# Attention and router block on eight cores: probabilities in two homes by head, and another order of work around the last two heads

## The chip, the cores and the metric

The kernel runs on the 8 cores of one Trainium2 chip, the same program on each core with other data. The time is the device time of the slowest core in microseconds (us). The median of three runs of the kernel before is 239.22 us (238.09 to 240.81). All cores are independent: there is no exchange between them.

## The reference

Two sequences of 1024 tokens with 256 channels go through one block with adaptive modulation:

```python
mod = (silu(c) @ wmod).reshape(2, 6, 1, -1)            # sa, ca, ga, sb, cb, gb
h = layernorm(x) * (1 + ca) + sa
x = x + ga * attention(h)                              # 16 heads of 128, rotary, causal softmax
h = layernorm(x) * (1 + cb) + sb
x = x + gb * ffn(h)                                    # dense + shared low rank + 2 of 6 low-rank experts

def attention(x):
    q, k, v = x @ Wq + bq, x @ Wk + bk, x @ Wv + bv    # per head, q scaled and both q, k rotated
    sim = where(causal, -max, q @ k.T)
    return softmax(sim) @ v @ Wo + bo
```

Everything is float32. Each core owns 256 queries of one sequence, spread evenly over it, and computes all 16 heads for them.

## The kernel before, in words

Each float32 operand of a product is split into a high and a low part, and a product is three passes: high by high, low by high, high by low (`PASSES`). ScalarE makes the high part (functions that end in `_hi`), VectorE or GpSimd makes the low one by a subtraction (`_lo`).

Per head h, the work is this. TensorE computes `keys` (two halves of 512 tokens, "first" and "second" keys) and `queries` into three banks of PSUM (`work`, given out in turn by the list in `work_order`, L54). VectorE adds the bias and multiplies by the rotation tables (`keys_rotate`, `queries_rotate`); SyncE's queue copies the halves of the partitions crosswise (`swap`, L322); GpSimd adds the two parts of the keys (`add_keys`, L257), VectorE those of the queries. ScalarE's `keys_hi` (L733) and `queries_hi` (L739), GpSimd's `lo_keys` (L262) and VectorE's `queries_lo` make the operands of `score` (L451). The 256 own queries are two tiles: tile 1 sees 1024 keys (six matmuls), tile 0 sees 512 (three).

VectorE's `maximum` (L946) adds the mask, writes the scores to `probs` in SBUF and takes the row maxima; ScalarE's `exponential` (L712) works on `probs` in place. `merge_tiles` copies three corners of tile 0 into unused places of tile 1, so that nine blocks of 128 suffice; ScalarE does it for heads 0 to 13, VectorE for heads 14 and 15. TensorE's `turn_probs` (L468) transposes the nine blocks in three groups i = 0, 1, 2; the groups go to the two `turned` banks in turn, but (14, 2) has a bank of `work`. ScalarE's `probs_hi` and VectorE's `probs_lo` bring them to SBUF. `gather` (L493) multiplies tokens by the probabilities of a pair of heads (48 matmuls, two banks; first blocks 3 and 4, then the rest), `values` (L511) applies the weights of the values per head, `project` (L529) the output weights, and VectorE's `accumulate` adds the result to `y`. After the last head come the second normalisation, the router and the feed-forward part.

Every engine has its own queue, in an order written out by hand: the loop over `STEPS` for heads 0 to 13 and straight code for heads 14 and 15 (TensorE from L614, ScalarE from L841, VectorE from L1136, GpSimd from L1326). An engine executes its queue in order; between engines there are counting semaphores. Three of them matter here:

- `t_ready`: `maximum` of head h waits until the last transpose of head h - 1 is through, since both heads use the same `probs` (L950).
- `pt_lo` counts the groups whose low parts are taken. `turn_probs(h, 0)` waits for all three of head h - 1, `turn_probs(h, 1)` for two (L472, L476). Group (14, 2) has another semaphore, so VectorE counts it by hand once it and group (14, 1) are done:

```python
dve.wait_ge(work_freed, freed("t2", h))          # L1147
dve.wait_ge(pt_lo, turn_count(h, 1))
nc.vector.sem_inc(pt_lo, 1)
```

- `work_freed` and `work_ready` count the uses of the `work` banks in the order of `work_order`; `values` of heads 12 and 13 also wait until both gathers of their pair are split (`gathered_lo`).

In the step of head 13, the scores of head 14 stand between the two halves of the gather of heads 12 and 13 (L610). ScalarE's part of that step ends with `probs_hi(13, 2)`, `queries_hi(14)`, `queries_hi(15)`, `keys_hi(14, 1)`; then it splits the weights of the values. GpSimd's part is `lo_keys(14, 0)`, `lo_keys(14, 1)`, two `add_keys` and two `lo_keys` of head 15, a `split_lo`, and `scale_output`, which ScalarE's `split_hi` of the output weights waits for. The notation (14, 2) below means head 14, group 2; (15, 1) of scores, maxima and exponentials means head 15, tile 1.

Of the kernel before, what the change touches and what calls it, by code (L numbers as in the profile page):

```python
# [8 lines left out]
ALU = mybir.AluOpType  # L9
# [44 lines left out]
def work_order():  # L54

    uses = []
    for h in STEPS:
        pair_done = h >= 2
        if h % 2 == 0:
            uses += [("k0", h + 2)] + [("o", h - 2)] * pair_done + [("q", h + 2), ("k1", h + 2)] + [("o", h - 1)] * pair_done  # L60
        else:
            uses += [("y", h - 3)] * pair_done + [("k0", h + 2), ("q", h + 2)]
            if h in GATE_HEADS:
                uses += [("gate", GATE_HEADS.index(h))]
            uses += [("y", h - 2)] * pair_done + [("k1", h + 2)]
            if h >= 0:
                uses += [("g0", h // 2), ("g1", h // 2)]
    h = HEADS
    uses += [("t2", h - 2), ("o", h - 4), ("o", h - 3), ("y", h - 4), ("y", h - 3), ("g0", h // 2 - 1), ("g1", h // 2 - 1)]
    uses += [("o", h - 2), ("o", h - 1), ("bias", 0), ("y", h - 2), ("y", h - 1)]  # L70
    return {use: n for n, use in enumerate(uses)}


def build(nc, dram, out):
    with ExitStack() as ctx:
# [24 lines left out]
        swapped_q = sb("swapped_q", [P, 2, OWN])  # L100
        kT = hi_lo("kT", [P, 2, N])
        qT = hi_lo("qT", [P, 2, OWN])
        probs = sb("probs", [P, sum(TILE_KEYS)])
        neg_max = sb("neg_max", [P, 2, QT])
        row_sum = sb("row_sum", [P, 2, QT])
        inv_sum = sb("inv_sum", [P, 4, QT])
# [24 lines left out]


        x_sb = swapped[:].rearrange("p a c n -> p (a c n)").rearrange("p (t c) -> p t c", c=DIM)
        wmod = [probs[:, 0:KC * CH].rearrange("p (k n) -> p k n", k=KC), wmod_late[:, 0], wmod_late[:, 1]]

        late = turn[:].rearrange("p a b c n -> p (a b c n)")
        late_at = [0]
# [85 lines left out]
        def pt_place(x, h, i):  # L223
            return pT[x][:, h % 2, TURN_SLOTS[i], :]

        def prob_tile(t):
            return probs[:, PROB_AT[t]:PROB_AT[t] + TILE_KEYS[t]]

        def k_turned(g, c):
            return turn[:, g, c, 0, :]  # L230
# [135 lines left out]
        def _(pe):  # L366
# [101 lines left out]
            def turn_probs(h, i):  # L468
                if i == 0:
                    pe.wait_ge(exp_done, nth(h, 1))  # L470
                    if h >= 1:
                        pe.wait_ge(pt_lo, turn_count(h - 1, 2))  # L472
                elif i == 1:
                    pe.wait_ge(exp_done, QT * (h + 1))
                    if h >= 1:
                        pe.wait_ge(pt_lo, turn_count(h - 1, 1))  # L476
                else:
                    pe.wait_ge(merged, h + 1)
                    if h == HEADS - 2:
                        claim("t2", h)  # L480
                    else:
                        pe.wait_ge(pt_lo, turn_count(h, 0))
                if h == 0 and i < 2:
                    pe.wait_ge(htok_ok, JB)
                out_ps = turn_bank(h, i)
                for n, (t, j) in enumerate(TURNS[i]):
                    at = PROB_AT[t] + j * P
                    mm = nc.tensor.transpose(out_ps[:, n * P:(n + 1) * P], probs[:, at:at + P], ident[:, :])  # L488
                    if n == 0 and (h, i) == (HEADS - 2, 2):
                        mm.then_inc(work_ready, 1)  # L490
                mm.then_inc(t_ready, 1)
# [120 lines left out]
                            score(h + 1, 0)  # L612

            h = HEADS - 2  # L614
            turn_probs(h, 0)
            turn_probs(h, 1)
            score(h + 1, 1)
            turn_probs(h, 2)
            score(h + 1, 0)
            values(h - 2)  # L620
            values(h - 1)
            turn_probs(h + 1, 0)
            project(h - 2)
            turn_probs(h + 1, 1)
# [44 lines left out]
        def _(act):  # L669
# [42 lines left out]
            def exponential(h, t):  # L712
                act.wait_ge(max_done, nth(h, t))
                if h >= 2:
                    act.wait_ge(inv_done, h - 1)
                nc.scalar.activation(prob_tile(t), prob_tile(t), ACT.Exp, bias=neg_max[:, h % 2, t:t + 1], scale=-1.0,  # L716
                                     accum_out=row_sum[:, h % 2, t:t + 1]).then_inc(exp_done, 1)

            def merge_tiles(h):

                act.wait_ge(exp_done, QT * (h + 1))
                for g in range(MERGED):
                    rows = slice(g * OWN_IN_BLOCK, (g + 1) * OWN_IN_BLOCK)
                    last = nc.scalar.activation(prob_tile(1)[rows, (JB - MERGED + g) * P:N],
                                                prob_tile(0)[rows, g * P:MERGED * P], ACT.Copy)
                last.then_inc(merged, 1)

            def probs_hi(h, i):
# [47 lines left out]
            for h in STEPS:  # L776
# [12 lines left out]
                elif h % 2 == 0 and h >= 2:  # L789

                    for c in range(CHUNKS):
                        keys_hi(h + 1, c)
                    exponential(h, 1)
                    values_hi(h - 2)
                    exponential(h, 0)
                    probs_hi(h, 0)
                    split_hi(*splits.pop(0))
                    probs_hi(h, 1)
                    merge_tiles(h)
                    values_hi(h - 1)  # L800
                    probs_hi(h, 2)
                elif h == 0:
                    exponential(h, 0)
                    keys_hi(h + 1, 0)
                    exponential(h, 1)
                    queries_hi(h + 1)
                    probs_hi(h, 0)
                    merge_tiles(h)
                    probs_hi(h, 1)
                    keys_hi(h + 1, 1)  # L810
                    probs_hi(h, 2)
                elif h == 1:
                    exponential(h, 1)
                    exponential(h, 0)
                    split_hi("q", 2)
                    probs_hi(h, 0)
                    merge_tiles(h)
                    probs_hi(h, 1)
                    keys_hi(h + 1, 0)
                    probs_hi(h, 2)  # L820
                    queries_hi(h + 1)
                    queries_hi(h + 2)
                    keys_hi(h + 1, 1)
                elif h >= 1:
                    exponential(h, 1)
                    exponential(h, 0)
                    probs_hi(h, 0)
                    keys_hi(h + 1, 0)
                    probs_hi(h, 1)
                    merge_tiles(h)  # L830
                    probs_hi(h, 2)
                    queries_hi(h + 1)
                    queries_hi(h + 2)
                    keys_hi(h + 1, 1)
                for n, pair in splits:
                    if (n, pair) != ("q", 2):
                        split_hi(n, pair)
# [6 lines left out]
            exponential(h, 1)  # L844
            keys_hi(h + 1, 1)
            exponential(h, 0)
            gathered_hi(h // 2 - 1, 1)
            for i in range(len(TURNS)):
                probs_hi(h, i)
            split_hi("o", h // 2 - 1)  # L850
            values_hi(h - 2)
            exponential(h + 1, 1)
            exponential(h + 1, 0)
            values_hi(h - 1)
            probs_hi(h + 1, 0)
            probs_hi(h + 1, 1)
            split_hi("v", h // 2)
# [33 lines left out]
        def _(dve):  # L891
# [54 lines left out]
            def maximum(h, t):  # L946

                dve.wait_ge(s_ready, nth(h, t))
                if h >= 1:
                    dve.wait_ge(t_ready, turn_count(h - 1, 2))  # L950
                nc.vector.tensor_tensor_reduce(out=prob_tile(t), in0=scores[t][:, :],  # L951
                                               in1=mask[:, PROB_AT[t]:PROB_AT[t] + TILE_KEYS[t]], scale=-1.0,
                                               scalar=BIG, op0=ALU.add, op1=ALU.min,
                                               accum_out=neg_max[:, h % 2, t:t + 1]).then_inc(max_done, 1)
# [24 lines left out]
            def merge_tiles(h):  # L979

                dve.wait_ge(exp_done, QT * (h + 1))
                for g in range(MERGED):
                    rows = slice(g * OWN_IN_BLOCK, (g + 1) * OWN_IN_BLOCK)
                    last = nc.vector.tensor_reduce(prob_tile(1)[rows, (JB - MERGED + g) * P:N],
                                                   prob_tile(0)[rows, g * P:MERGED * P].unsqueeze(2), AX.X, ALU.max)
                last.then_inc(merged, 1)

            def gathered_lo(p, k):
# [148 lines left out]
            maximum(h, 1)  # L1137
            gathered_lo(h // 2 - 1, 0)
            maximum(h, 0)
            merge_tiles(h)  # L1140
            gathered_lo(h // 2 - 1, 1)
            probs_lo(h, 0)
            maximum(h + 1, 1)
            probs_lo(h, 2)
            maximum(h + 1, 0)
            probs_lo(h, 1)
            dve.wait_ge(work_freed, freed("t2", h))  # L1147
            dve.wait_ge(pt_lo, turn_count(h, 1))
            nc.vector.sem_inc(pt_lo, 1)
            values_lo(h - 2)  # L1150
            inverse(h)
            merge_tiles(h + 1)
            values_lo(h - 1)
            probs_lo(h + 1, 0)
            probs_lo(h + 1, 1)
            accumulate(h - 2)
# [241 lines left out]
```

## Time and profile before

| | |
|---|---|
| time, median of three runs | 239.22 us (238.09 to 240.81) |
| the profiled execution's own time | 238.28 us |
| its span, slowest core (core 4) | 236.5 us |
| spans of the eight cores | 232.9 to 236.5 us |
| TensorE busy | 218.9 us (93%) |
| VectorE, ScalarE, GpSimd busy | 171.7 (73%), 144.9 (61%), 151.2 (64%) us |
| chain that ended last, by engine | TensorE 69%, VectorE 8%, ScalarE 6%, GpSimd 6%, DMA 4% |

A busy share is the mean over stages that have different limits. The chain is the series of instructions and waits that leads back from the last instruction of the slowest core. Times of a view count from the first instruction of that core. Durations overlap a little: a matmul's row runs until its result lands, while the next one starts before. A row of a window gives its ends, its length, the busy time of TensorE's matmuls, its weight loads, VectorE, ScalarE and GpSimd (each with its number of instructions), then the granted TensorE clock as a share of full speed, the DMA share and GB/s. PE is TensorE, DVE VectorE, ACT ScalarE, POOL GpSimd; xN at the end of a row is a number of instructions that the row groups.

### The profile page before, as it was taken

The numbers are of one execution on the slowest core, as the hardware profiler recorded it, in microseconds if no ns is written. First come the engines' busy times: TensorE is split into PE (matmuls) and PEld (weight loads), VectorE is DVE, ScalarE is ACT, GpSimd is POOL, SyncE is SP. The second block draws the span as 40 slices with busy tenths as digits, with TensorE's granted clock in tenths as the row PEclk, the third lists the DMA queues.
The fourth block names the chain that finished last, engine by engine and source line by source line (L and its number), as shares of the span: only waits on it lengthen the run. The fifth ranks groups of instructions, "written<-read, shape, count | busy, mean of one in ns | idle before, by whom it ended". The sixth has DMA issues, their size and how long they took to land.

```text
span 236.5 us, 4040 instructions; the slowest of 8 cores (232.9 to 236.5 us)
## 1 busy us (share of the span) xinstructions
PE 218.9 (93%) x1292; PEld 189.8 (80%) x1292; DVE 171.7 (73%) x348; ACT 144.9 (61%) x307; POOL 151.2 (64%) x140
## 2 busy tenths in 40 slices
PE   6598988899999999999999899999999999979983
PEld 4576866698889888988897778987998897869871
DVE  2588878956797679667957788588848885792673
ACT  5365886945874588358816874587458545762450
POOL 2040384769980999199927998699469826887000
PEclk9679999999999999999999999999999999999999
DMA  6983376746454426443582252415311521110001
GB/s 143 303 279 100 80 156 176 158 99 147 105 155 104 124 69 153 112 92 71 102 242 80 55 145 69 133 44 157 69 44 46 155 69 46 44 47 0 3 1 44
DMA packets 22901, 24.98 MB, mean 106 GB/s; under 512 B 3952, under 2 KB 17760, under 8 KB 22880
## 3 DMA queue, kind: packets, MB, share of 16 engines
q1 hardware_dynamic: 22736, 24.72, 41.3%
q8 instruction: 11, 0.18, 0.4%
q14 instruction: 10, 0.08, 0.2%
q10 hardware_dynamic: 144, 0.00, 0.0%
HBM read 13.96 MB, written 0.26 MB: 60 GB/s over the span
## 4 chain that ended last, share of the span: by engine, by line
PE 69%; DVE 8%; ACT 6%; POOL 6%; issue 4%; DMA 4%; SPq 1%; DVEq 0%; ACTq 0%; POOLq 0%
PE work L506 22%; PE work L433 15%; PE scores L464 11%; PE turned L488 5%; PE work L535 5%; PE work L524 4%; DMA probs<-in_L_wmod 3%; ACT probs L716 2%; POOL turn L260 2%; POOL kT_lo L265 2%; PE work L446 2%; DVE turn L962 2%; PE work L388 1%; ACT kT_hi L737 1%; DMA swapped<-turn 1%
## 5 line engine op out<-in xcount | busy, mean ns | idle before, releaser
L265 POOL TENSOR_TENSOR kT_lo<-turn,kT_hi 128x512 fp32r<-128x512 f32 x30 | 38.5, 1296 | 38.9 <-ACT kT_hi L737 38.5
L260 POOL TENSOR_TENSOR turn<-turn,swapped 128x512 f32<-128x512 f32 x31 | 39.7, 1291 | 10.4 <-DMA swapped<-turn 10.3
L962 DVE SCALAR_TENSOR_TENSOR turn<-work,bk_t,rot_k 128x1024 f32<-128x1024 f32 x32 | 40.9, 1279 | 2.2 <-PE work L433 2.2
L506 PE MATMUL work<-pT_hi,h_tok_lo 128*128 128x512 f32 (+7 forms) x128 | 40.4, 315 | 0.0
L506 PE MATMUL work<-pT_hi,h_tok_hi 128*128 128x512 f32 (+7 forms) x128 | 40.3, 315 | 0.0
L506 PE MATMUL work<-pT_lo,h_tok_hi 128*128 128x512 f32 (+7 forms) x128 | 40.3, 315 | 0.0
L716 ACT ACTIVATE probs<-probs,neg_max 128x512 f32<-128x512 f32 (+1 forms) x32 | 29.8, 933 | 12.6 <-DVE neg_max L951 12.6
L951 DVE CUSTOM_DVE_ANT_0 probs<-scores,mask_t 128x512 f32<-128x512 f32 (+1 forms) x32 | 29.6, 954 | 9.2 <-PE scores L464 8.5
L976 DVE TENSOR_TENSOR pT_lo<-turned,pT_hi 128x384 fp32r<-128x384 f32 x47 | 25.7, 551 | 6.3 <-ACT pT_hi L730 6.3
L730 ACT ACTIVATE pT_hi<-turned 128x384 fp32r<-128x384 f32 x47 | 22.9, 490 | 9.0 <-PE turned L488 8.7
L488 PE MATMUL turned<-ident_t,probs 128*128 128x128 f32 x141 | 23.6, 279 | 3.7 <-DVE pT_lo L976 1.5
L506 PEld LDWEIGHTS work<-pT_hi,h_tok_hi 128*128 128x128 f32 x128 | 24.2, 189 | 1.4 <-issue 0.2
L506 PEld LDWEIGHTS work<-pT_lo,h_tok_hi 128*128 128x128 f32 x128 | 24.3, 189 | 1.1
L506 PEld LDWEIGHTS work<-pT_hi,h_tok_lo 128*128 128x128 f32 x128 | 24.2, 189 | 1.0
L737 ACT ACTIVATE kT_hi<-turn 128x512 fp32r<-128x512 f32 x32 | 19.9, 626 | 6.6 <-POOL turn L260 6.4
L990 DVE TENSOR_TENSOR gT_lo<-work,gT_hi 128x512 fp32r<-128x512 f32 x15 | 10.3, 690 | 18.1 <-ACT gT_hi L747 18.0
L488 PEld LDWEIGHTS turned<-ident_t,probs 128*128 128x128 f32 x141 | 16.0, 140 | 8.5 <-ACT probs L716 4.5
L433 PE MATMUL work<-hT_hi,wk_hi 128*128 128x512 f32 x64 | 20.7, 405 | 0.0
L464 PE MATMUL scores<-kT_hi,qT_hi 128*128 128x512 f32 x48 | 20.4, 425 | 0.3 <-ACT h_tok_lo L709 0.3
L433 PE MATMUL work<-hT_lo,wk_hi 128*128 128x512 f32 x64 | 20.1, 393 | 0.6 <-DVE hT_lo L924 0.6
L433 PE MATMUL work<-hT_hi,wk_lo 128*128 128x512 f32 x64 | 19.9, 392 | 0.0
L743 ACT ACTIVATE qT_hi<-turn_q 128x256 fp32r<-128x256 f32 x16 | 6.7, 416 | 21.6 <-DVE turn_q L1004 21.6
(172 smaller groups left out, 517.7 us busy)
## 6 DMA issues: line engine op xcount, KB each, us to landing
swapped<-turn SPq DMA_DIRECT2D x64, 128.0 KB, 2.3
wk_raw<-in_L_attn_Wk SPq DMA_DIRECT2D x8, 256.0 KB, 3.8
wq_raw<-in_L_attn_Wq SPq DMA_DIRECT2D x8, 256.0 KB, 4.7
swapped_q<-turn_q SPq DMA_DIRECT2D x32, 64.0 KB, 2.0
wv_raw<-in_L_attn_Wv SPq DMA_DIRECT2D x8, 256.0 KB, 3.3
wo_raw<-in_L_attn_Wo SPq DMA_DIRECT2D x8, 256.0 KB, 4.2
swapped<-in_x SPq DMA_DIRECT2D x4, 256.0 KB, 5.2
rot_k<-in_rot_k SPq DMA_DIRECT2D x2, 512.0 KB, 7.5
```

The lines of the kernel that those rows point to most:

```text
L260: engine.tensor_tensor(k_turned(h % 2, c), k_turned(h % 2, c), swapped[:, h % 2, c, :], ALU.add).then_inc(k_added, 1)
L265: engine.tensor_tensor(kT[1][:, h % 2, at], k_turned(h % 2, c), kT[0][:, h % 2, at], ALU.subtract).then_inc(k_lo, 1)
L433: mm = nc.tensor.matmul(out_ps[:, :], weight_at("k", x, h, kc, slice(e * DH, (e + 1) * DH)), hT[z][:, kc, c * CH:(c + 1) * CH], start=n == ...
L464: mm = nc.tensor.matmul(scores[t][:, c * CH:(c + 1) * CH], qT[x][:, h % 2, t * P:(t + 1) * P], kT[z][:, h % 2, c * CH:(c + 1) * CH], start ...
L488: mm = nc.tensor.transpose(out_ps[:, n * P:(n + 1) * P], probs[:, at:at + P], ident[:, :])
L506: mm = nc.tensor.matmul(out_ps[:, :, late:to], h_tok[x][:, j, k * P:(k + 1) * P], seen, start=j == GATHER_FIRST[0] and n == 0, stop=j == G ...
L716: nc.scalar.activation(prob_tile(t), prob_tile(t), ACT.Exp, bias=neg_max[:, h % 2, t:t + 1], scale=-1.0, accum_out=row_sum[:, h % 2, t:t + ...
L730: nc.scalar.activation(pt_place(0, h, i), turn_bank(h, i).rearrange("p (j x) -> p j x", x=P), ACT.Copy).then_inc(pt_hi, 1)
L737: nc.scalar.activation(kT[0][:, h % 2, c * CH:(c + 1) * CH], k_turned(h % 2, c), ACT.Copy).then_inc(k_hi, 1)
L951: nc.vector.tensor_tensor_reduce(out=prob_tile(t), in0=scores[t][:, :], in1=mask[:, PROB_AT[t]:PROB_AT[t] + TILE_KEYS[t]], scale=-1.0, sca ...
L962: nc.vector.scalar_tensor_tensor(out=turn[:, h % 2, c], in0=src, scalar=bk[:, h:h + 1], in1=rot_k[:, :, c * CH:(c + 1) * CH], op0=ALU.add, ...
L976: nc.vector.tensor_tensor(pt_place(1, h, i), turn_bank(h, i).rearrange("p (j x) -> p j x", x=P), pt_place(0, h, i), ALU.subtract).then_inc ...
```

## The change

`probs` gets a second copy, and head h uses copy h % 2 (`prob_tile(h, t)`); `maximum` of head h then waits for the last transpose of head h - 2. TensorE's order for heads 14 and 15 puts both score tiles of head 15 ahead of transposes of head 14, and group (14, 2) behind `values` of heads 12 and 13; the list of banks follows. In the step of head 13, ScalarE does `keys_hi(14, 1)` ahead of the two `queries_hi`. The corner copies of head 14 go from VectorE to ScalarE. ScalarE's and VectorE's orders for heads 14 and 15 are changed to suit. The places where only `probs` or `prob_tile` gets its new index are left out below.

```diff
-    uses += [("t2", h - 2), ("o", h - 4), ("o", h - 3), ("y", h - 4), ("y", h - 3), ("g0", h // 2 - 1), ("g1", h // 2 - 1)]
+    uses += [("o", h - 4), ("o", h - 3), ("t2", h - 2), ("y", h - 4), ("y", h - 3), ("g0", h // 2 - 1), ("g1", h // 2 - 1)]
...
-        probs = sb("probs", [P, sum(TILE_KEYS)])
+        probs = sb("probs", [P, 2, sum(TILE_KEYS)])
...
-        def prob_tile(t):
-            return probs[:, PROB_AT[t]:PROB_AT[t] + TILE_KEYS[t]]
+        def prob_tile(h, t):
+            return probs[:, h % 2, PROB_AT[t]:PROB_AT[t] + TILE_KEYS[t]]
...
             h = HEADS - 2
+            score(h + 1, 1)
             turn_probs(h, 0)
+            score(h + 1, 0)
             turn_probs(h, 1)
-            score(h + 1, 1)
-            turn_probs(h, 2)
-            score(h + 1, 0)
             values(h - 2)
             values(h - 1)
+            turn_probs(h, 2)
             turn_probs(h + 1, 0)
             project(h - 2)
...
                     probs_hi(h, 2)
+                    if h == HEADS - 3:
+                        keys_hi(h + 1, 1)
                     queries_hi(h + 1)
                     queries_hi(h + 2)
-                    keys_hi(h + 1, 1)
+                    if h < HEADS - 3:
+                        keys_hi(h + 1, 1)
...
             exponential(h, 1)
             keys_hi(h + 1, 1)
             exponential(h, 0)
+            merge_tiles(h)
             gathered_hi(h // 2 - 1, 1)
-            for i in range(len(TURNS)):
-                probs_hi(h, i)
+            probs_hi(h, 0)
+            exponential(h + 1, 1)
             split_hi("o", h // 2 - 1)
+            probs_hi(h, 1)
             values_hi(h - 2)
-            exponential(h + 1, 1)
             exponential(h + 1, 0)
             values_hi(h - 1)
+            probs_hi(h, 2)
             probs_hi(h + 1, 0)
...
-                if h >= 1:
-                    dve.wait_ge(t_ready, turn_count(h - 1, 2))
+                if h >= 2:
+                    dve.wait_ge(t_ready, turn_count(h - 2, 2))
...
             maximum(h, 1)
             gathered_lo(h // 2 - 1, 0)
             maximum(h, 0)
-            merge_tiles(h)
+            maximum(h + 1, 1)
             gathered_lo(h // 2 - 1, 1)
             probs_lo(h, 0)
-            maximum(h + 1, 1)
-            probs_lo(h, 2)
             maximum(h + 1, 0)
             probs_lo(h, 1)
+            values_lo(h - 2)
+            values_lo(h - 1)
+            inverse(h)
+            probs_lo(h, 2)
             dve.wait_ge(work_freed, freed("t2", h))
             dve.wait_ge(pt_lo, turn_count(h, 1))
             nc.vector.sem_inc(pt_lo, 1)
-            values_lo(h - 2)
-            inverse(h)
             merge_tiles(h + 1)
-            values_lo(h - 1)
             probs_lo(h + 1, 0)
```

## Rows read from the trace of the kernel before

**Rows 1.** Chain that ended last, prices of TensorE's groups: start us, us, what.

```profile
182.98 0.72 PE work L524 x6
183.70 0.33 PE turned L488 x3
184.03 2.09 PE scores L464 x9
...
189.70 0.71 PE work L535 x6
```

**Rows 2.** The same chain, where it leaves TensorE near the end.

```profile
197.04 1.28 POOL kT_lo L265
...
206.71 1.94 ACT probs L716 x4
```

**Rows 3.** Timeline of TensorE: start us, us, what, [idle before <-releaser].

```profile
196.57 0.48 PE L464 MATMUL scores<-kT_hi,qT_hi 128*128 128x512 f32 x1
...
198.38 0.50 PE L464 MATMUL scores<-kT_lo,qT_hi 128*128 128x512 f32 x1 [0.41 <-POOL kT_lo L265]
...
199.41 0.31 PE L506 MATMUL work<-pT_hi,h_tok_hi 128*128 128x320 f32 x1
...
201.93 0.55 PE L488 MATMUL turned<-ident_t,probs 128*128 128x128 f32 x3
...
208.09 0.52 PE L488 MATMUL turned<-ident_t,probs 128*128 128x128 f32 x3 [0.98 <-DVEq L1149]
...
209.39 0.49 PE L488 MATMUL turned<-ident_t,probs 128*128 128x128 f32 x3
...
211.56 0.48 PE L506 MATMUL work<-pT_hi,h_tok_hi 128*128 128x512 f32 x1
```

**Rows 4.** Windows: busy time of each engine in the stretch of the change.

```profile
196.57:211.56 14.99, 12.72 (x80) 10.66 (x80) 11.25 (x26) 10.64 (x23) 12.87 (x11) 1.00 0.14 39
```

**Rows 5.** Timeline of VectorE.

```profile
198.91 1.22 DVE L951 CUSTOM_DVE_ANT_0 probs<-scores,mask_t 128x1024 f32<-128x1024 f32 x1 [2.01 <-PE scores L464]
...
200.06 0.69 DVE L990 TENSOR_TENSOR gT_lo<-work,gT_hi 128x512 fp32r<-128x512 f32 x1
...
207.35 0.55 DVE L976 TENSOR_TENSOR pT_lo<-turned,pT_hi 128x384 fp32r<-128x384 f32 x1
...
211.23 1.88 DVE L1026 SCALAR_TENSOR_TENSOR y<-work,inv_sum,y 128x256 f32<-128x256 f32 x4
```

**Rows 6.** Timeline of ScalarE.

```profile
190.12 1.25 ACT L724 ACTIVATE probs<-probs 32x384 f32<-32x384 f32 x3
...
196.35 0.61 ACT L737 ACTIVATE kT_hi<-turn 128x512 fp32r<-128x512 f32 x1
...
200.18 1.15 ACT L716 ACTIVATE probs<-probs,neg_max 128x1024 f32<-128x1024 f32 x1
...
201.33 0.61 ACT L737 ACTIVATE kT_hi<-turn 128x512 fp32r<-128x512 f32 x1
201.85 0.71 ACT L716 ACTIVATE probs<-probs,neg_max 128x512 f32<-128x512 f32 x1
...
203.03 0.85 ACT L730 ACTIVATE pT_hi<-turned 128x384 fp32r<-128x384 f32 x2
...
205.83 0.63 ACT L689 ACTIVATE wo_hi<-wo_raw 128x512 fp32r<-128x512 f32 x1 [0.33 <-POOL wo_raw L1259]
206.43 0.38 ACT L756 ACTIVATE oT_hi<-work 128x256 fp32r<-128x256 f32 x1
```

**Rows 7.** Timelines of TensorE and windows at the start: core 4, then core 6.

```profile
8.49 0.77 PE L388 MATMUL work<-c_silu,probs 128*128 128x1 f32 x3 [3.09 <-DMA probs<-in_L_wmod]
...
8.50:13.70 5.20, 5.20 (x25) 5.20 (x26) 3.31 (x14) 0.82 (x2) 1.88 (x2) 0.50 1.02 299
...
8.10 1.20 PE L388 MATMUL work<-c_silu,probs 128*128 128x1 f32 x5 [2.05 <-DMA probs<-in_L_wmod]
...
8.50:13.70 5.20, 5.20 (x25) 5.11 (x26) 2.64 (x12) 1.18 (x3) 0.70 (x1) 1.00 0.90 178
```

More of the change, by code:

```diff
@@ L133, in build @@
         x_sb = swapped[:].rearrange("p a c n -> p (a c n)").rearrange("p (t c) -> p t c", c=DIM)
-        wmod = [probs[:, 0:KC * CH].rearrange("p (k n) -> p k n", k=KC), wmod_late[:, 0], wmod_late[:, 1]]
+        wmod = [probs[:, 0, 0:KC * CH].rearrange("p (k n) -> p k n", k=KC), wmod_late[:, 0], wmod_late[:, 1]]
         late = turn[:].rearrange("p a b c n -> p (a b c n)")
@@ L487, in turn_probs @@
                     at = PROB_AT[t] + j * P
-                    mm = nc.tensor.transpose(out_ps[:, n * P:(n + 1) * P], probs[:, at:at + P], ident[:, :])
+                    mm = nc.tensor.transpose(out_ps[:, n * P:(n + 1) * P], probs[:, h % 2, at:at + P], ident[:, :])
                     if n == 0 and (h, i) == (HEADS - 2, 2):
@@ L715, in exponential @@
                     act.wait_ge(inv_done, h - 1)
-                nc.scalar.activation(prob_tile(t), prob_tile(t), ACT.Exp, bias=neg_max[:, h % 2, t:t + 1], scale=-1.0,
+                nc.scalar.activation(prob_tile(h, t), prob_tile(h, t), ACT.Exp, bias=neg_max[:, h % 2, t:t + 1], scale=-1.0,
                                      accum_out=row_sum[:, h % 2, t:t + 1]).then_inc(exp_done, 1)
@@ L723, in merge_tiles @@
                     rows = slice(g * OWN_IN_BLOCK, (g + 1) * OWN_IN_BLOCK)
-                    last = nc.scalar.activation(prob_tile(1)[rows, (JB - MERGED + g) * P:N],
-                                                prob_tile(0)[rows, g * P:MERGED * P], ACT.Copy)
+                    last = nc.scalar.activation(prob_tile(h, 1)[rows, (JB - MERGED + g) * P:N],
+                                                prob_tile(h, 0)[rows, g * P:MERGED * P], ACT.Copy)
                 last.then_inc(merged, 1)
@@ L948, in maximum @@
                 dve.wait_ge(s_ready, nth(h, t))
-                if h >= 1:
-                    dve.wait_ge(t_ready, turn_count(h - 1, 2))
-                nc.vector.tensor_tensor_reduce(out=prob_tile(t), in0=scores[t][:, :],
+                if h >= 2:
+                    dve.wait_ge(t_ready, turn_count(h - 2, 2))
+                nc.vector.tensor_tensor_reduce(out=prob_tile(h, t), in0=scores[t][:, :],
                                                in1=mask[:, PROB_AT[t]:PROB_AT[t] + TILE_KEYS[t]], scale=-1.0,
@@ L983, in merge_tiles @@
                     rows = slice(g * OWN_IN_BLOCK, (g + 1) * OWN_IN_BLOCK)
-                    last = nc.vector.tensor_reduce(prob_tile(1)[rows, (JB - MERGED + g) * P:N],
-                                                   prob_tile(0)[rows, g * P:MERGED * P].unsqueeze(2), AX.X, ALU.max)
+                    last = nc.vector.tensor_reduce(prob_tile(h, 1)[rows, (JB - MERGED + g) * P:N],
+                                                   prob_tile(h, 0)[rows, g * P:MERGED * P].unsqueeze(2), AX.X, ALU.max)
                 last.then_inc(merged, 1)
```

## The prediction

> **What bounds the kernel now.** I read the chain of waits first, then TensorE's own timeline over the stretch the change touches, then VectorE's and ScalarE's timelines in that stretch. For most of the run the chain is TensorE's own work, back to back; [rows 1] gives the price of each kind of group there: values 0.72 us, three transposes 0.33, nine score matmuls 2.09 (0.23 each), a projection 0.71. Near the end, from the scores of head 14 to the last gather, the chain leaves TensorE and runs over GpSimd and ScalarE [rows 2]. In [rows 3] the reader is to see where TensorE stands still: 0.41 us in score(14, 1) for the low half of the keys, and 0.98 us before turn_probs(15, 0), which waits for VectorE's hand-made count. [Rows 4] bounds what can be won: of the 14.99 us from score(14, 1) to the last gather TensorE is busy 12.72, so 2.27 us is all that a better order could give, 0.95% of 239.22.
>
> Heads 0 to 13 stay as they are. There, score(h, 1) follows turn_probs(h - 1, 2) in TensorE's own queue, so the wait that `maximum` loses was met whenever its scores were ready. The second home can matter for head 15 alone.
>
> **Second keys ahead of queries.** Before, keys_hi(14, 1) starts at 196.35 on ScalarE [rows 6], behind two queries_hi; GpSimd's low half of it takes 1.28 from 197.04 [rows 2]; score(14, 1) waits for that. Moved ahead, it needs only the sum that GpSimd made in the step before, and runs while ScalarE waited for queries. The queries are put back by nothing, since their own sums come later. The nine matmuls from 196.57 to 199.41 took 2.84 instead of about 2.1 [rows 3, 1]: **0.7 us removed**. The maxima of head 14 and its first exponential move from 198.91 and 200.18 to 198.2 and 199.5 [rows 5, 6]; the last gather before the end stage finishes at 201.2 instead of 201.93 [rows 3].
>
> **Head 15's scores first.** TensorE now comes to score(15, 1) at 201.2. Its second half needs keys_hi(15, 1), which stands on ScalarE behind exponential(14, 1): 1.15 later (200.18 to 201.33) plus 0.61 [rows 6], so 201.3; GpSimd's low half adds 0.08 (196.35 + 0.61 to 197.04) and 1.28: 202.6. Five of the six matmuls are through by then; the last waits about 0.2 and ends at 203.15 (0.50, as after the wait in [rows 3]). maximum(15, 1) starts at once; from a maximum's start to its exponential is 1.27 (198.91 to 200.18 [rows 5, 6]), so exponential(15, 1) starts at **204.45 instead of 206.71** [rows 2]. GpSimd's scale_output, which held ScalarE for 0.33 at 205.83 before [rows 6], moves up with its low keys by 0.7 and is done at 205.1.
>
> **Copies by ScalarE.** merge_tiles(14) costs 1.25 there (head 13's at 190.12 [rows 6]) and as much less on VectorE. It is hidden: the exponentials of head 14 end at 202.0, the copies at 203.2, gathered_hi and probs_hi(14, 0) at 204.2, and max(15, 1) is not there before 204.4. With that cover gone (scores more than 0.2 earlier) the copies would be on the path. On VectorE gathered_lo(6, 1) is now behind maximum(15, 1): 204.33 + 0.69 [rows 5]; values(12) waits for it until 205.2, but ScalarE comes for the result only at 206.6, by the next sum. Twice 0.72 and the transposes turn_probs(14, 2) follow, all done by 207.2.
>
> **The new queue.** What decides is the order on ScalarE behind exponential(15, 1). From 204.45: the exponential 1.15, split_hi of the output weights 0.60 (205.83 to 206.43), probs_hi(14, 1) 0.36 (two take 0.85, one 0.49), values_hi(12) 0.28 (206.43 to 206.71), exponential(15, 0) 0.71, values_hi(13) 0.28, probs_hi(14, 2) 0.49 [rows 6, 2]. Sum 3.87: 208.3. VectorE's probs_lo(14, 2), now the last of the three, takes 0.55 and 0.03 to start: 208.9. Its count releases turn_probs(15, 0) 0.19 later (207.35 + 0.55 to 208.09 [rows 5, 3]): 209.1, **1.0 us later than before**. The wait on the shared bank is unchanged in kind: what was probs_lo(14, 1) at 207.9 is now probs_lo(14, 2) at 208.9, and everything of head 15 is queued behind it on TensorE.
>
> **Part of that comes back.** From turn_probs(15, 0) to turn_probs(15, 1) is 1.30 [rows 3]: 210.4. project(13), which before came at 210.5 because values_lo(13) was late, now finds it ready and follows at once. But the gather needs probs_lo(15, 1): transposes 0.49, ScalarE 0.49, VectorE 0.55 and starts of about 0.15 in all after 210.4, so 212.1, where TensorE itself would be free at 211.7. Before, it began at 211.56 [rows 3]. Net **+0.5 us**. Behind it VectorE's four accumulations (1.88 [rows 5]) and the last probs_lo move with the gather, and all the rest keeps its order.
>
> **What the trace doesn't show.** Odd heads' probabilities lie at new addresses, and what is allocated behind them moves. The nearest rows are ScalarE's copies of keys, which have two homes already: 0.61 for head 14 and 0.61 for head 15 [rows 6]. I take nothing, and 0.1 either way over the stage. The slots on ScalarE I bound by 0.1 below, and by the 0.4 us by which the queue could be held up again at split_hi, as in [rows 6], above: +0.2 to +0.9.
>
> One thing speaks against the change more strongly. TensorE would now stand idle from 207.2 to 209.1, 1.9 us, its longest wait since the start. In the start of this run, core 4 idled 3.09 us and was granted 0.50 of its clock, 1.2 GHz, in the 5.2 us that follow; core 6 idled 2.05 us and was granted 1.00 [rows 7]. The Trainium skill, page "TensorE: Matmul & The Clock Gate", section "What's actually happening", says that the throttled clock is the default and activity releases it; by that rule the work behind such a pause would run at the lower clock. Core 4's 0.50 agrees, core 6's pause is the one closer in length and went unpunished.
>
> **Rivals.** *The gain reaches the end (chance 0.20).* If ScalarE's order costs less than I add up, because exponential(15, 1) starts 2.26 earlier, the 0.7 of the keys arrives at the gather: -0.7, 238.5. For it: GpSimd's and ScalarE's waits in the old chain [rows 2] all move up. Against it: seven instructions now stand between that exponential and the count that TensorE waits for. *The clock falls (0.06).* Price: 5.2 us at half the clock lose 2.6; with +0.5, +3.1: 242.3, slower. It decides once the pause nears the 3.09 us of core 4; 2.05 us did not do it. *The head 15 order does nothing (in the forecast's width).* In before, maximum(15, 1) needed turn_probs(14, 2), only just ahead of it, so the second home alone frees next to nothing.
>
> **Numbers.** Forecast, chance 0.70: 238.28 of the profiled execution + 0.5 = 238.8; that execution lies 0.94 under the median shown, so in its terms 239.22 + 0.5 = 239.7. Runs of before spread from 238.09 to 240.81, and I allow 0.9 either way for a median. Low: 238.5 of the faster rival less 0.3, 238.2; high: 239.22 + 0.9 + 0.9, 241.0. Left out are the clock and the edges. One per cent, 2.4 us, is about what can be told from no change. Faster than that is more than the 2.27 us of [rows 4] and would need luck: 0.05. Slower by that: the clock and chance, 0.08. Within: 0.87.
>
> **What would show it.** Right: no wait for low keys in score(14, 1); exponential(15, 1) near 204.5; turn_probs(15, 0) near 209.1 after about 1.9 us of idling, released by VectorE's count; project(13) without its wait; the gather 0.5 later; granted clock 1.00 throughout. Wrong: the count coming before 208.1, or a clock under 1.00 behind the pause; or a change in heads 0 to 13, whose distances should not move.

## The result: the order costs about what was summed, and the clock costs as much again and more

The changed kernel takes 240.68 us (median of 20 runs), the kernel before 239.41 (20 runs); the ratio is 1.0054, with a 95% interval of 1.0033 to 1.0075, or about 1.3 us slower. A second series of 12 runs gave 1.0032 (1.0006 to 1.0057), about 0.8 us. Ratios leave out the few executions in which half of the chip was slowed or that lie over 1.5% above the fastest, two of the changed kernel's 20 here. The forecast was 0.5 us slower. The time lies within 1% and inside the range, but the size in the first series is more than double, and the step that made the difference is the one on TensorE's clock.

### The profile after

First the order. TensorE's timeline of the slowest core (core 3; start us, us, engine line, what, and in brackets the idle time ahead with what ended it):

```profile
196.19 0.48 PE L464 MATMUL scores<-kT_hi,qT_hi 128*128 128x512 f32 x1
...
202.29 0.51 PE L464 MATMUL scores<-kT_lo,qT_hi 128*128 128x512 f32 x1
...
204.82 0.36 PE L524 MATMUL work<-gT_hi,wv_hi 128*128 128x256 f32 x1 [0.67 <-DVE gT_lo L995]
...
206.32 0.49 PE L488 MATMUL work<-ident_t,probs 128*128 128x128 f32 x3
208.70 0.52 PE L488 MATMUL turned<-ident_t,probs 128*128 128x128 f32 x3 [1.89 <-DVEq L1156]
...
209.77 0.49 PE L488 MATMUL turned<-ident_t,probs 128*128 128x128 f32 x3
210.02 0.46 PE L535 MATMUL work<-wo_hi,oT_hi 128*128 128x256 f32 x1
...
211.35 0.84 PE L488 MATMUL turned<-ident_t,probs 128*128 128x128 f32 x3
211.84 0.78 PE L506 MATMUL work<-pT_hi,h_tok_hi 128*128 128x512 f32 x1
```

On this core score(14, 1) starts at 196.19, 0.38 earlier than in [rows 3], which is another core of another execution; I count from there. The wait of 0.41 for low keys in score(14, 1) is gone. turn_probs(15, 0) is at 208.70, 12.51 after the start, against 208.09 - 196.57 = 11.52 in [rows 3]: 0.99 later, behind 1.89 us of idling that ends with VectorE's count. Then look at the rows behind it: a projection's first matmul takes 0.46 at 210.02, three transposes 0.84 (before 0.49) and a gather matmul of 512 columns 0.78 (0.48 at 211.56 in [rows 3]). The array runs at half speed there, though not at once: on this core the transposes at 208.70 and 209.77 still take 0.52 and 0.49, while on cores 2, 4 and 7 the first transposes behind the pause already take 0.79 to 0.86. ScalarE's timeline of the same core shows the queue that holds the count back:

```profile
199.11 1.15 ACT L716 ACTIVATE probs<-probs,neg_max 128x1024 f32<-128x1024 f32 x1 [0.80 <-DVE neg_max L956]
...
204.10 1.15 ACT L716 ACTIVATE probs<-probs,neg_max 128x1024 f32<-128x1024 f32 x1 [0.21 <-DVE neg_max L956]
...
205.25 0.61 ACT L689 ACTIVATE wo_hi<-wo_raw 128x512 fp32r<-128x512 f32 x1
...
206.40 0.72 ACT L716 ACTIVATE probs<-probs,neg_max 128x512 f32<-128x512 f32 x1
...
207.37 0.49 ACT L730 ACTIVATE pT_hi<-work 128x384 fp32r<-128x384 f32 x1
```

exponential(15, 1) starts at 204.10, 7.91 after score(14, 1), and probs_hi(14, 2) ends at 207.86, 3.76 later, with the weights, two copies, a transposed group and exponential(15, 0) in between.

The granted clock in windows of that core, from the pause on (ends, length, busy time of TensorE, its weight loads, VectorE, ScalarE and GpSimd, then the clock, DMA share and GB/s):

```profile
206.50:208.70 2.20, 0.31 (x3) 0.10 (x2) 1.67 (x6) 1.37 (x5) 2.12 (x3) 1.00 0.00 0
208.70:211.00 2.30, 2.30 (x17) 2.30 (x18) 1.91 (x5) 1.19 (x3) 0.93 (x1) 0.81 0.40 114
211.00:212.00 1.00, 1.00 (x7) 1.00 (x7) 1.00 (x3) 0.31 (x1) 0.61 (x1) 0.50 0.08 16
212.00:213.00 1.00, 1.00 (x4) 0.81 (x4) 0.87 (x3) 0.49 (x1) 1.00 (x2) 0.50 0.00 0
213.00:214.00 1.00, 1.00 (x7) 0.86 (x6) 0.71 (x3) 0.06 (x1) 0.91 (x1) 0.73 0.00 0
```

Core 0 had the same pause and kept its clock; its timeline of TensorE and its window:

```profile
209.13 0.52 PE L488 MATMUL turned<-ident_t,probs 128*128 128x128 f32 x3 [1.88 <-DVEq L1156]
...
210.20 0.49 PE L488 MATMUL turned<-ident_t,probs 128*128 128x128 f32 x3
...
211.23 0.49 PE L488 MATMUL turned<-ident_t,probs 128*128 128x128 f32 x3
211.96 0.47 PE L506 MATMUL work<-pT_hi,h_tok_hi 128*128 128x512 f32 x1 [0.23 <-DVE pT_lo L981]
```

```profile
208.70:211.00 2.30, 1.87 (x17) 1.90 (x18) 1.98 (x5) 0.77 (x2) 1.30 (x2) 1.00 0.38 88
211.00:212.00 1.00, 0.77 (x8) 0.56 (x6) 0.75 (x2) 0.98 (x3) 0.19 (x1) 1.00 0.21 70
```

On core 0 the waits are those of the forecast: none ahead of project(13), and one of 0.23 for probs_lo(15, 1) before the gather. turn_probs(15, 1) is 1.07 behind turn_probs(15, 0), where 1.30 was summed. Cores 0, 1 and 6 look like this. Cores 2, 3, 4, 5 and 7 fell to 0.50.

Since the stage starts up to 5.1 us earlier on one core than on another of the same execution, and its own length does not vary so, all that follows is told in distances: from the first matmul of score(14, 1) to the first one of turn_probs(15, 0), of the gather of heads 14 and 15, and of values(14), each worked out as a difference of two starts in TensorE's timeline. On cores at full clock they agree within 0.06 us among the eight cores of a kernel.

| kernel | turn (15, 0) | idle before it | gather | values(14) | cores that fell | ratio (95% interval) |
|---|---|---|---|---|---|---|
| before | 11.52 | 0.98 | 14.99 | 22.30 | 0 of 8 | 1 |
| changed | 12.51 | 1.89 | 15.34 | 22.72; fallen 23.72 to 23.91 | 5 of 8 | 1.0054 (1.0033 to 1.0075) |
| changed, second series | 12.51 | 1.89 | 15.34 | 22.72; fallen 23.70 to 23.79 | 4 of 8 | 1.0032 (1.0006 to 1.0057) |
| e1_warm_pause | 12.51 | 0.16 | 15.34 | 22.71 | 0 of 8 | 1.0007 (0.9982 to 1.0032) |
| e5_one_dummy | 12.51 | 1.45 | 15.33 | 22.71 | 0 of 8 | one execution |
| e8_keys_late | 13.21 | 1.89 | 16.04 | 23.42; fallen 24.56 | 1 of 8 | one execution |
| e2_own_bank | 10.46 | none | 14.91 | 22.28 | 0 of 8 | 1.0026 (0.9995 to 1.0056) |
| e6_exp_later | 12.06 | 1.44 | 14.89 | 22.26 | 0 of 8 | 0.9998 (0.9962 to 1.0033) |
| e7_both | 10.46 | none | 14.45 | 21.83 | 0 of 8 | 0.9984 (0.9947 to 1.0021) |
| e9_copies_scalar | 10.46 | none | 14.43 | 21.81 | 0 of 8 | 1.0002 (0.9973 to 1.0031) |
| e4_homes_only | 11.43 | 0.90 | 14.99 | 22.29 | 0 of 8 | 1.0015 (0.9990 to 1.0040) |
| e3_keys_only | 10.83 | 0.98 | 14.31 | 21.62 | 0 of 8 | 0.9975 (0.9950 to 1.0000) |
| e10_keys_again | 10.83 | 0.98 | 14.31 | 21.62 | 0 of 8 | 0.9972 (0.9946 to 0.9998) |

"Fell" is a granted clock under 1.00 between 12 and 17 us after the start of the stage; the distances are those of cores that kept theirs, where "fallen" doesn't stand with them. From values(14) to the end the kernel before takes 17.57 us in the mean of the eight cores, the changed one 17.59: all that was lost was lost ahead of values(14).

### The profile page after: what moved, and what is told of

Its sections match the earlier page's. It is cut to its first block and busy times, and to the rows that moved or that the text cites. A ratio compares the mean times of both kernels' runs of the same rounds, so it can differ in the third digit from the quotient of the medians.

```text
span 237.5 us, 4038 instructions; the slowest of 8 cores (235.7 to 237.5 us)
## 1 busy us (share of the span) xinstructions
PE 220.7 (93%) x1292; PEld 191.4 (81%) x1292; DVE 171.9 (72%) x345; ACT 146.6 (62%) x310; POOL 151.4 (64%) x140
```

## The experiments

Theory A: the new order costs about 0.4 us, and the clock that falls behind the pause costs another 1.0 or more on the cores that it hits; the slowest core sets the time, so a few fallen cores are enough. Theory B: the clock only goes along; the loss beyond 0.5 us is from the order or from the second home.

### Keeping TensorE busy in the pause

```diff
             turn_probs(h, 2)
+            pe.wait_ge(max_done, nth(h + 1, 1))
+            keep_warm(scores[1], 4)
             turn_probs(h + 1, 0)
```

> The changed kernel with four idle matmuls of 256 columns on the scores bank between turn_probs(14, 2) and turn_probs(15, 0), in the pause of 1.89 us; nothing else moves. Theory A (the new order costs about 0.4 us, and the half clock that five of eight cores fall to behind the pause costs another 1.0 on those cores): granted clock 1.00 on all cores from 206 to 220 us, turn_probs(15, 0) as late as in the changed kernel, ratio to before 1.001 to 1.003. Theory B (the clock only goes along with it; the loss beyond 0.5 us comes from the order itself or the second home): clock mended or not, ratio stays at 1.005.

TensorE's timeline and the window of its core 3:

```profile
205.59 1.89 PE L369 MATMUL scores<-ones 128*128 128x256 f32 x8
207.64 0.52 PE L488 MATMUL turned<-ident_t,probs 128*128 128x128 f32 x3 [0.16 <-DVEq L1158]
```

```profile
206.50:212.00 5.50, 5.12 (x34) 4.30 (x33) 4.80 (x12) 2.30 (x5) 3.67 (x4) 1.00 0.17 51
```

The idle time is 0.16 instead of 1.89, turn_probs(15, 0) comes no sooner (12.51), and all eight cores keep 1.00 and reach values(14) at 22.71. The ratio falls from 1.0054 to 1.0007, a little under the 1.001 to 1.003 of Theory A, which its interval covers; the 1.005 of Theory B lies outside it. Over the runs compared and all their cores the mean granted clock is 0.987, as in the kernel before run beside it (0.987), against 0.980 and 0.983 in the two series of the changed kernel; the mean span is 0.36 us above that of before (236.24 against 235.88), against 0.80 in the second series of the change (236.70 against 235.90). So Theory A holds: the order is worth +0.4, the clock the rest. The dummies compute nothing that is used and bring the turn no sooner; what they change is the clock. Against the second series alone the two intervals overlap, and there it is the eight equal distances that carry the verdict.

With one call instead of four:

```diff
+            pe.wait_ge(max_done, nth(h + 1, 1))
+            keep_warm(scores[1], 1)
```

> The changed kernel with one idle matmul call (two rows of 256 columns, 0.46 us) at the start of the pause instead of four, so that about 1.4 us of idling stays. Theory A with the clock tied to the length of the idle time: between the changed kernel (1.89 us idle, five of eight cores at half clock) and the kernel before (0.98 us, none): fewer than five cores fall, none or one or two. Theory B (any wait at this place does it): five or more. Distances on a core that keeps its clock: from score(14, 1) to the gather 15.34 us, to values(14) 22.7, as in the changed kernel.

```profile
206.47 0.60 PE L369 MATMUL scores<-ones 128*128 128x256 f32 x2
208.52 0.52 PE L488 MATMUL turned<-ident_t,probs 128*128 128x128 f32 x3 [1.45 <-DVEq L1158]
```

With 1.45 us of idling left no core fell. It is one execution, but e6_exp_later below leaves 1.44 us in another order, and none of its eight cores fell either; over all runs compared, its mean granted clock is 0.986, against 0.987 in the kernel before run beside it. Theory A had allowed none to two, Theory B asked for five or more, which did not come.

### One part at a time

The early keys alone, on the kernel before:

```diff
                     probs_hi(h, 2)
+                    if h == HEADS - 3:
+                        keys_hi(h + 1, 1)
                     queries_hi(h + 1)
                     queries_hi(h + 2)
-                    keys_hi(h + 1, 1)
+                    if h < HEADS - 3:
+                        keys_hi(h + 1, 1)
```

> The kernel before with one part of the change alone: keys_hi(14, 1) ahead of the two queries_hi. Working of the prediction: the wait of 0.41 us in score(14, 1) goes, everything behind it up to the gather moves by 0.7 us, since GpSimd's chain to scale_output moves as well: ratio 0.997, the pause before turn_probs(15, 0) stays 0.98, clock 1.00. Rival: the 0.7 us ends in ScalarE's or VectorE's queue and the gather begins where it began: ratio 1.000.

> The kernel before with the early second keys of head 14 alone, a second time, for a closer interval beside the run with the copies on ScalarE. Distance from score(14, 1) to values(14) 21.62 as measured, against 22.31: ratio 0.997, interval clear of 1.000. If the 0.69 us were lost behind the stage, ratio 1.000.

TensorE's timeline of core 3 in the first of the two, the rows with a wait:

```profile
200.36 0.55 PE L488 MATMUL turned<-ident_t,probs 128*128 128x128 f32 x3 [0.26 <-ACT probs L716]
...
205.74 0.52 PE L488 MATMUL turned<-ident_t,probs 128*128 128x128 f32 x3 [0.98 <-DVEq L1152]
...
208.18 0.36 PE L535 MATMUL work<-wo_hi,oT_hi 128*128 128x256 f32 x1 [0.64 <-DVE oT_lo L1003]
```

The wait for low keys is gone, the others are as before (0.26, 0.98, 0.64), and every distance is 0.69 shorter: 21.62 against 22.30. Two series give 0.9975 and 0.9972; the interval of the first reaches 1.0000, that of the second ends at 0.9998. With one instruction moved, this version has the lowest ratio of all that were run.

The second home alone, all orders as before:

```diff
-        probs = sb("probs", [P, sum(TILE_KEYS)])
+        probs = sb("probs", [P, 2, sum(TILE_KEYS)])
...
-                if h >= 1:
-                    dve.wait_ge(t_ready, turn_count(h - 1, 2))
+                if h >= 2:
+                    dve.wait_ge(t_ready, turn_count(h - 2, 2))
```

> The kernel before with the second home of the probabilities and the wait on head h - 2 alone, all orders as before. Working of the prediction: nothing moves by more than 0.1 us, ratio 1.000, within 0.002. Rival (Theory B in part): the other addresses cost something in each of the 16 heads, ratio 1.003 or more, spread over the run and not over the end.

```profile
199.44 0.50 PE L464 MATMUL scores<-kT_lo,qT_hi 128*128 128x512 f32 x1 [0.41 <-POOL kT_lo L265]
...
209.06 0.54 PE L488 MATMUL turned<-ident_t,probs 128*128 128x128 f32 x3 [0.89 <-ACT probs L716]
```

maximum(15, 1) is now free of the transposes, and turn_probs(15, 0) is 0.09 earlier, released by ScalarE's exponential instead of VectorE's count. At the gather nothing is left of it (14.99). The ratio, 1.0015, is not clear of 1, and no distance is longer; a cost in every head, 1.003 or more by the rival, is not seen, though the interval ends at 1.004.

The change without the early keys:

```diff
                     probs_hi(h, 2)
-                    if h == HEADS - 3:
-                        keys_hi(h + 1, 1)
                     queries_hi(h + 1)
                     queries_hi(h + 2)
-                    if h < HEADS - 3:
-                        keys_hi(h + 1, 1)
+                    keys_hi(h + 1, 1)
```

> The changed kernel without one part: keys_hi(14, 1) back behind the two queries_hi. Theory A: the parts add up, so everything behind score(14, 1) is 0.65 to 0.7 us later than in the changed kernel: the gather at 16.0 on cores with full clock, the pause before turn_probs(15, 0) again 1.89 us and some cores at half clock. Rival: the early keys are eaten by ScalarE's queue, and the gather stays at 15.3.

Its core 7, the only one that fell, TensorE's timeline and windows:

```profile
207.41 0.76 PE L488 MATMUL turned<-ident_t,probs 128*128 128x128 f32 x3 [1.89 <-DVEq L1153]
```

```profile
206.00:208.00 2.00, 0.59 (x4) 0.62 (x5) 1.59 (x5) 0.57 (x2) 1.92 (x2) 0.89 0.00 0
208.00:212.00 4.00, 4.00 (x22) 3.91 (x22) 2.49 (x6) 1.90 (x4) 1.12 (x2) 0.63 0.22 66
```

All distances are 0.70 longer than in the change, with the same pause of 1.89. The parts add up: keys -0.69, second home 0, so the new order around heads 14 and 15 is +0.40 + 0.69 = +1.1 us by itself, before any clock; 23.42 - 22.30 in this run is the same 1.1. The copies of head 14 on ScalarE are part of it and were not tried alone.

### What the new order waits for

turn_probs(15, 0) waits for a count of three groups, though it writes only the bank of group (14, 0):

```diff
-                    if h >= 1:
+                    if h == HEADS - 1:
+                        pe.wait_ge(pt_lo, turn_count(h - 1, 0))
+                    elif h >= 1:
                         pe.wait_ge(pt_lo, turn_count(h - 1, 2))
```

> The changed kernel, where turn_probs(15, 0) waits only for the low part of group (14, 0), whose bank it takes, and not for the count of all three groups. Theory A: the pause of 1.89 us is gone; TensorE goes on at 206.6 with turn_probs(15, 0) and waits in two shorter pieces (about 0.5 us before project(12), about 1.2 us before turn_probs(15, 2)); clock 1.00; the gather about 0.5 us earlier than on the cores of the changed kernel that kept their clock, so ratio 0.999 to 1.001. Theory B: ratio 1.003 to 1.005, the 0.5 us of the wait alone won at most.

```profile
205.07 0.35 PE L537 MATMUL work<-wo_hi,oT_hi 128*128 128x256 f32 x1 [0.24 <-POOL wo_lo L1251]
...
208.31 0.52 PE L490 MATMUL turned<-ident_t,probs 128*128 128x128 f32 x3 [1.24 <-DVE pT_lo L983]
```

The pause is split into two shorter ones, the clock stays, and the gather is 0.43 earlier than in the change, at 14.91, near the 0.5 of Theory A. The pieces are 0.24, where about 0.5 was expected, and 1.24. values(14) is where it was in the kernel before (22.28). The ratio, 1.0026, is above the 0.999 to 1.001 expected; its interval holds both that and Theory B's lower end, so this ratio alone decides nothing. The distances do.

One instruction moved on ScalarE:

```diff
-            exponential(h + 1, 0)
             values_hi(h - 1)
             probs_hi(h, 2)
+            exponential(h + 1, 0)
             probs_hi(h + 1, 0)
```

> The changed kernel with one instruction of ScalarE moved: exponential(15, 0) behind values_hi(13) and probs_hi(14, 2), so that 0.7 us leave the queue between exponential(15, 1) and the count that TensorE waits for. Theory A (that queue sets turn_probs(15, 0)): it comes at 11.9 us after score(14, 1) instead of 12.5, the pause is 1.3 us, the gather begins at 14.65 instead of 15.34, most cores keep their clock; ratio to before 0.997 to 0.999. Rival (VectorE's own work sets it): the turn moves by less than 0.2 us, ratio 1.003 to 1.005.

```profile
211.44 0.52 PE L488 MATMUL turned<-ident_t,probs 128*128 128x128 f32 x3 [1.44 <-DVEq L1156]
```

The turn comes 0.45 earlier and not 0.6, the gather at 14.89 and not 14.65. So ScalarE's queue does set it (the rival allowed 0.2), but only two thirds of what leaves the queue arrive. The trace shows why: probs_hi(14, 2) now starts at 10.66, just when the transposes of turn_probs(14, 2) that it reads are through (10.14 + 0.49 = 10.63), so TensorE's own order holds the rest. The ratio of 0.9998 misses what was expected, 0.997 to 0.999, although its interval covers it.

Both edits together:

> The kernel of the run before with, in addition, turn_probs(15, 0) waiting for its own bank only. Theory A: no pause over about 1 us is left, the gather begins at 14.2 us after score(14, 1), 0.8 earlier than in the kernel before; clock 1.00; ratio 0.996 to 0.998. Rival: VectorE's chain (copies of head 15, then two low parts) already sets the gather, and it begins at 14.6 as without the added edit; ratio 0.998 to 1.000.

```profile
209.83 0.52 PE L490 MATMUL turned<-ident_t,probs 128*128 128x128 f32 x3 [0.81 <-DVE pT_lo L983]
```

The gather begins at 14.45, between the two expectations (14.2 and 14.6). turn_probs(15, 2) now waits 0.81 for a low part of VectorE that stands behind the copies of head 15. The ratio of 0.9984 lies in the rival's range, and its interval holds both. From values(14) to the end, four cores of this profile take 17.50 to 17.59 us and the other four 17.84 to 18.01, though TensorE's wait in the router is 0.56 us on all eight; so the gain does not reach the end on every core, and why is open. To see whether the copies of head 15 were the bound, they went to ScalarE, on top of the own-bank edit:

```diff
             probs_hi(h + 1, 0)
+            merge_tiles(h + 1)
             probs_hi(h + 1, 1)
...
-            merge_tiles(h + 1)
             probs_lo(h + 1, 0)
```

The first of these places is ScalarE's, the second VectorE's.

> The changed kernel with turn_probs(15, 0) waiting for its own bank only (as in the earlier run) and, in addition, the corner copies of head 15 on ScalarE behind probs_hi(15, 0) instead of on VectorE ahead of its low parts. Theory A (VectorE's queue is the bound once the pause is gone): turn_probs(15, 2) at 13.2 us after score(14, 1) instead of 14.45, the gather at 14.1 instead of 14.91, values(14) at 21.5 against 22.31 in the kernel before; clock 1.00; ratio 0.995 to 0.998. Rival (ScalarE's queue is as full, and the 1.25 us only moves): values(14) at 22.0 or later, ratio 0.999 or more.

```profile
209.48 0.47 PE L508 MATMUL work<-pT_hi,h_tok_hi 128*128 128x512 f32 x1 [0.65 <-DVE pT_lo L984]
```

turn_probs(15, 2) is at 13.23, as expected, and no longer waits. But the gather waits 0.65 for probs_lo(15, 1), whose high part stands behind the copies on ScalarE: 14.43 instead of 14.1. values(14) at 21.81 lies between Theory A's 21.5 and the rival's 22.0, and the ratio of 1.0002 is the rival's. And of the 0.49 that is won at values(14), 0.33 goes again in the router, where the mean from values(14) to the end is 17.90 instead of 17.57. The chain of waits of its core 3 shows where:

```profile
227.57 0.02 DVEq L1214
227.59 0.40 issue
227.99 0.18 DVE turn L1215
```

The 0.40 of "issue" stands on all eight cores in place of 0.05; VectorE's queue waits there for nothing that the profile shows. Its queue is three instructions shorter than in the other variants of the change (342 against 345). That number alone is not the cause: the change had already taken three such copies from this queue (348 before), and TensorE's wait at this place of the router is 0.56 us on all eight cores of both, against 0.90 here. What causes it is open.

### The change once more

> The changed kernel again, on the same chip as the two others, to see how often cores fall to half clock behind the pause of 1.89 us. Theory A: some but not all cores fall, values(14) 22.7 on the others and 23.7 to 23.9 on these; ratio 1.002 to 1.007, by how many fall. Theory B: ratio 1.005 with no core fallen.

Its cores 1 (fell) and 3 (kept), TensorE's timeline and a window of each:

```profile
207.84 0.72 PE L488 MATMUL turned<-ident_t,probs 128*128 128x128 f32 x3 [1.88 <-DVEq L1156]
...
209.64 0.84 PE L488 MATMUL turned<-ident_t,probs 128*128 128x128 f32 x3
```

```profile
207.84:212.00 4.16, 4.16 (x22) 4.16 (x23) 2.69 (x7) 1.50 (x3) 1.33 (x2) 0.59 0.25 63
```

```profile
207.79 0.52 PE L488 MATMUL turned<-ident_t,probs 128*128 128x128 f32 x3 [1.90 <-DVEq L1156]
```

```profile
206.50:212.00 5.50, 3.98 (x29) 3.61 (x30) 4.69 (x12) 2.45 (x6) 3.67 (x4) 1.00 0.19 51
```

Four cores of eight fell: 2, 5 and 7, which had fallen in the first profile too, and 1, which had not; 3 and 4 kept their clock this time. Over the 18 runs compared in the first series no core is spared: the mean clock of each is between 0.978 and 0.985 (0.983 to 0.988 in the kernel before of the second series). The smaller ratio, 1.0032, fits with fewer fallen cores (mean clock 0.983 against 0.980), but two series do not show that this is why.

## Why the prediction was right and where it was wrong

**What could be won, and that heads 0 to 13 stay.** Right. e4_homes_only shows the second home without effect at the gather, and the time from values(14) to the end did not move.

**Early keys, 0.7 us.** Right: 0.69 in e3_keys_only, and 0.70 when taken out of the change. All of it reaches values(14) if nothing else is changed; the faster rival's -0.7 is the time of that part alone.

**Head 15's scores first.** Right: exponential(15, 1) 7.91 after score(14, 1), where 204.45 - 196.57 = 7.88 was summed. The copies on ScalarE were hidden, as summed: they take 1.27, and ScalarE still waits 0.21 for the maxima at 204.10.

**The queue on ScalarE, turn_probs(15, 0) 1.0 later.** Right in place and size: 0.99, released by VectorE's count. e6_exp_later and e2_own_bank show both halves of the cause, the queue and the count that asks for more than the bank needs.

**What comes back, net +0.5.** The mechanism was right (project(13) without its wait, then the low part of (15, 1)); the term was a little too large: the gather came 0.35 later, values(14) 0.40 later. The mis-sized piece is the 1.30 from turn_probs(15, 0) to turn_probs(15, 1), copied from [rows 3], which measured 1.07: not only project(13) finds its operands ready, but project(12) too. It follows turn_probs(15, 0) by 0.28 (core 0 of the changed kernel) instead of 0.51 (core 4 of the kernel before):

```profile
208.60 0.36 PE L535 MATMUL work<-wo_hi,oT_hi 128*128 128x256 f32 x1
...
209.41 0.36 PE L535 MATMUL work<-wo_hi,oT_hi 128*128 128x256 f32 x1
```

The way from turn_probs(15, 1) to the gather took 1.76 against 1.68 summed, which gives 0.08 of it back.

**The clock.** Wrong, and this is the step that failed: "core 6's pause is the one closer in length and went unpunished", with a chance of 0.06 for the fall and "granted clock 1.00 throughout" as the forecast. Ten of the 24 cores profiled with a pause of 1.89 us fell to 1.2 GHz behind it.

The Trainium skill's page "TensorE: Matmul & The Clock Gate", section "What's actually happening", had the direction: it tells of the throttled clock as the default and of activity as what releases it. The trace agrees, on these ten cores.

Two faults lie in the reasoning. The first is that two cores were read and the trace has eight. At the same place in the start of the kernel before, core 6 is the only one that kept its clock. The other seven were granted 0.50 to 0.67 between 8.50 and 13.70 us, behind pauses of 1.62 to 3.72 us. The shortest is that of core 2, TensorE's timeline and a window:

```profile
7.51 2.18 PE L388 MATMUL work<-c_silu,probs 128*128 128x1 f32 x16 [1.62 <-DMA probs<-in_L_wmod]
```

```profile
8.50:13.70 5.20, 5.20 (x30) 4.72 (x29) 4.47 (x16) 3.13 (x6) 1.96 (x2) 0.67 0.97 300
```

The exception was taken for the rule. (These pauses are followed by matmuls of one column, so the start does not show by itself that the pause alone brings the fall; but it left no ground for 0.06.) The second fault is that the eight cores were not counted: the slowest one sets the time, so the chance that matters is that any of eight falls.

The price was too high, on the other hand: 2.6 us from core 4's start [rows 7], where the stretch behind this pause cost 1.0 to 1.2 us on a fallen core (23.70 to 23.91 against 22.72). The clock came back within the gather (0.73 from 213 to 214 us above), and part of the slow work fell into waits that the core would have had anyway (the 0.23 before the gather on core 0 is not there on core 3). With the order's +0.4 a fallen core is 1.4 to 1.6 us later than in the kernel before. The measured +1.3 and +0.8, both by the ratio, lie between that and the +0.4 of a run without a fallen core.

**The chances.** The sign and the size within 1% came out as the likeliest case had them, but by way of a case that had been given 0.06. That the time still lies in the range is luck: the range left the clock out, and the 0.9 us allowed for the scatter of a median happened to hold what the fallen cores added.

## What to carry to other kernels

A part that pays alone can be buried in a bundle: of these three, the early keys won 0.69 us, the second home nothing, and the new order lost 1.1 and the clock on top. Before a wait is moved to an engine's queue, count what stands between the new release and the waiter, and check whether the waiter needs that release at all: a count that stands for three banks held up a step that needed one. And where a reordering gathers TensorE's short waits into one longer pause, price the clock for the worst of all cores, not for the typical one, and read what every core of the old trace did behind its pauses; a few idle matmuls in the pause are the cheap test, and the cheap mend.

## What the runs showed of the hardware that was not expected

- A pause of 1.89 us in a run of work at full clock was followed by 1.2 GHz on 10 of 24 profiled cores (5, 4 and 1 of 8), though cores that fell and cores that did not ran the same program with the same distances up to that point; TensorE's rows show no difference between them ahead of the fall. Pauses of 1.44 and 1.45 us were followed by it on none of 16, that of 0.98 us on none of 24 (the kernel before and both series of the early keys).
- The stage is repeatable to 0.06 us between the cores of a kernel at full clock, while the time of a whole run spreads by over 3 us; the distances told apart edits of 0.1 us that no ratio did.
- Moving three short instructions from VectorE's queue to ScalarE's went with 0.35 us more of unexplained issue time on VectorE some 20 us later, on all eight cores (e9_copies_scalar), though moving three such instructions in the change had not. One kernel shows it; the cause was not tried.
